# A wave beside attention spread over seventeen quads instead of fifteen

### What is the reference?

```python
x = x + attention(_layernorm(x))                 # 32 heads, causal, latent q and kv
x = x + _wkv(time_decay, time_first, _layernorm(x), ctx_2048)
x = x + ffn(_layernorm(x))                       # 8 experts, 2 chosen per token, and a shared one

# _layernorm
m = jnp.mean(x, axis=axis, keepdims=True)
v = jnp.var(x, axis=axis, keepdims=True)
return (x - m) / jnp.sqrt(v + eps)

# one step of _wkv
q = jnp.maximum(pp, ww)
e1 = jnp.exp(pp - q)
e2 = jnp.exp(ww - q)
y_t = (e1 * aa + e2 * vt) / (e1 * bb + e2)
...
# the experts' choice
routing_weights, selected = jax.lax.top_k(probs, K)
```

### What was edited?

The spread (parts 2 and 13) moves out of the end of the quad in which GpSimd raises the power (parts 1 and 12) into the next quad, after its scores; the table for the quad's end is gone. The steps that follow the first spread come one quad later, those that follow the second one two quads later than before. A wave so takes seventeen quads, and the second wave of a chunk begins at quad 19 instead of 18. The loop after attention that runs GpSimd's leftover parts is two quads longer.

```diff
--- before.py
+++ after.py
@@ -64,14 +64,13 @@
 NQ = NCH * BQ
 
 
-PE_SLOTS = {0: (0,), 1: (1,), 7: (11,), 8: (12,), 9: (14,), 10: (17,), 12: (18,)}
-PE_END_SLOTS = {1: (2,), 8: (13,)}
-DVE_MID_SLOTS = {1: (1,), 8: (12,)}
-DVE_SLOTS = {0: (0,), 1: (2,), 2: (3, 4), 3: (6,), 4: (7, 8), 5: (9,), 6: (10,), 7: (11,), 8: (13,), 9: (14,), 10: (15,),
-             12: (18,)}
-ACT_SLOTS = {1: (0,), 2: (3,), 3: (5,), 8: (11,), 9: (13,), 10: (14,), 11: (17,)}
-POOL_SLOTS = {1: (1,), 2: (3,), 3: (6,), 5: (8, 9), 8: (12,), 9: (14,), 13: (19,), 14: (20,)}
-WAVE_STARTS = (4, 18)
+PE_SLOTS = {0: (0,), 1: (1,), 2: (2,), 8: (11,), 9: (12,), 10: (13,), 11: (14,), 12: (17,), 14: (18,)}
+DVE_MID_SLOTS = {1: (1,), 9: (12,)}
+DVE_SLOTS = {0: (0,), 2: (2,), 3: (3, 4), 4: (6,), 5: (7, 8), 6: (9,), 7: (10,), 8: (11,), 10: (13,), 11: (14,),
+             12: (15,), 14: (18,)}
+ACT_SLOTS = {1: (0,), 3: (3,), 4: (5,), 9: (11,), 11: (13,), 12: (14,), 13: (17,)}
+POOL_SLOTS = {1: (1,), 3: (3,), 4: (6,), 6: (8, 9), 9: (12,), 11: (14,), 15: (19,), 16: (20,)}
+WAVE_STARTS = (4, 19)
 MCOL = 128 + 2 * QR2 + KVLR + 2 * DR
 VCOL = KVLR + D
 LEAD = 6
@@ -733,7 +732,7 @@
                 for w, part in wave_parts(POOL_SLOTS, n) if n < NQ - 2 else ():
                     pool_part(w, part)
 
-            for part in sum((wave_parts(POOL_SLOTS, n) for n in range(NQ - 2, NQ + 2)), []):
+            for part in sum((wave_parts(POOL_SLOTS, n) for n in range(NQ - 2, NQ + 4)), []):
                 pool_part(*part)
 
             def low_act(t):
@@ -1730,8 +1729,6 @@
                         project_outputs(n // BC - 1, m)
                 if 1 <= n <= NQ:
                     transpose_probs(n - 1)
-                for w, part in wave_parts(PE_END_SLOTS, n):
-                    pe_part(w, part)
                 if c == 0 and k % BC == 2:
                     absorb_outputs(k // BC)
                 if c == 0 and k % BC == 0 and k // BC + 2 < NG:
```

### What does the profiler show before the change?

The page is one execution under the profiler, slowest core; times in us unless marked ns, Lnnn a source line. Parts: engine busy times, 40 slices in busy tenths (PEclk is TensorE's granted clock), DMA queues, the critical chain, the costliest instruction groups (busy, mean ns, idle before and its releaser), DMA issues.

```text
span 1059.4 us, 17349 instructions
## 1 busy us (share of the span) xinstructions
PE 932.8 (88%) x5249; PEld 705.9 (67%) x5249; DVE 692.2 (65%) x1432; ACT 497.5 (47%) x1691; POOL 565.7 (53%) x537
## 2 busy tenths in 40 slices
PE   5999699999998988998987999898978879988992
PEld 3668567767666766776765667676746657768982
DVE  1155756666679779769779767878645685544543
ACT  1312255555554564554554556455446364335550
POOL 1102444555566586676567577667538854423441
PEclk9987799999998999998999999899898989999995
DMA  9994256665543344342432453342112212113327
GB/s 286 271 263 126 64 150 208 195 184 163 154 127 85 97 131 117 101 131 80 128 106 80 115 177 103 102 134 69 45 41 79 78 31 70 51 51 111 111 82 247
DMA packets 79353, 130.95 MB, mean 124 GB/s; under 512 B 10624, under 2 KB 47936, under 8 KB 79264
## 3 DMA queue, kind: packets, MB, share of 16 engines
q1 hardware_dynamic: 62800, 82.76, 28.0%
q0 software_dynamic: 16464, 47.10, 14.3%
HBM read 71.98 MB, written 41.06 MB: 107 GB/s over the span
## 4 chain that ended last, share of the span: by engine, by line
PE 42%; POOL 20%; issue 15%; DVE 14%; ACT 4%; DMA 4%; SPq 0%; POOLq 0%; DVEq 0%; ACTq 0%
PE ps L1424 38%; POOL qa L642 7%; POOL p L647 4%; DMA qs<-qt 3%; PE ps L1542 2%; DVE qt L859 2%; DVE nmax L865 2%; ACT p L1273 1%; DVE ps L1099 1%; POOL hs L692 1%; POOL wo L714 1%; POOL actl L743 1%; DVE qa L856 1%; POOL e2b L668 1%; PE ps L1833 1%
## 5 line engine op out<-in xcount | busy, mean ns | idle before, releaser
L647 POOL TENSOR_TENSOR p<-p,pinv 128x512 f32<-128x512 f32 x128 | 133.0, 1039 | 205.1 <-DVE pinv L872 204.8
L1273 ACT ACTIVATE p<-ps,nmax 128x128 f32<-128x128 f32 x512 | 180.8, 367 | 113.9 <-DVE nmax L865 111.7
L642 POOL TENSOR_TENSOR qa<-qa,qs 128x512 f32<-128x512 f32 x128 | 163.3, 1276 | 49.0 <-DMA qs<-qt 48.9
L1424 PEld LDWEIGHTS ps<-ka,qa 128*128 128x128 f32 x1024 | 139.8, 198 | 3.6
L1424 PE MATMUL ps<-ka,qa 128*128 128x128 f32 x1024 | 138.5, 280 | 0.0
L1287 ACT ACTIVATE oTh<-ps 128x256 fp32r<-128x256 f32 x128 | 49.1, 384 | 188.3 <-PE ps L1424 188.3
L1424 PE MATMUL ps<-qn1h,mw 128*128 128x512 f32 x256 | 115.5, 451 | 9.6 <-DVE mw L779 6.5
L856 DVE TENSOR_TENSOR qa<-ps,rope 128x512 f32<-128x512 f32 x128 | 87.3, 682 | 51.5 <-PE ps L1424 51.0
L1424 PE MATMUL ps<-pT,ckv 128*64 128x256 f32 x512 | 86.0, 415 | 30.4 <-ACT pT L1280 30.1
L1273 ACT ACTIVATION_READ_ACCUMULATOR p<-ps,nmax 128x1 f32 x512 | 105.0, 205 | 0.0
L1424 PE MATMUL ps<-oTh,wo 128*128 128x512 f32 x256 | 100.6, 434 | 1.7 <-DVE oTl L877 0.9
(11 more groups left out here) (233 smaller groups left out, 1971.1 us busy)
## 6 DMA issues: line engine op xcount, KB each, us to landing
mw<-mws POOLq DMA_DIRECT2D x24, 1024.0 KB, 5.6
hs<-hrow SPq DMA_DIRECT2D x64, 258.0 KB, 7.9
qs<-qt SPq DMA_DIRECT2D x256, 64.0 KB
wo<-wos POOLq DMA_DIRECT2D x24, 512.0 KB, 4.0
mws<-mw SPq DMA_DIRECT2D x8, 1024.0 KB, 8.1
raw_m<-in_head SPq DMA_DIRECT2D x8, 896.0 KB, 6.2
raw_v<-in_head SPq DMA_DIRECT2D x8, 640.0 KB, 6.2
rows<-hs SPq DMA_DIRECT2D x39, 129.0 KB, 2.1
```

The costliest lines, as they stand in the source:

```text
L642: pool.tensor_tensor(query, query, qs[:, job % 2, :], ALU.subtract).then_inc(q_set, 1)
L647: pool.tensor_tensor(p[:, n % 3, :, :], p[:, n % 3, :, :], pinv[:, n % 3, :].unsqueeze(2).to_broadcast([128, HG, S]), ALU.mult).then_inc(s ...
L1273: last = act.activation(p[:, n % 3, hd, :], bank(S_BANK + n % 2)[:, hd * S:hd * S + S], ACT.Exp, bias=nmax[:, n % 2, hd:hd + 1], accum_out ...
L1424: return pe.matmul(out, lhsT, rhs, start=start, stop=stop, **kw)
```

### How fast was the old version?

| | |
|---|---|
| time, median of 3 runs | 1061.02 us (1060.37 to 1061.55) |
| the profiled execution | 1061.23 us, its span 1059.4 us |
| TensorE busy (PE) | 932.8 us, 88% |
| VectorE busy (DVE) | 692.2 us, 65% |
| ScalarE busy (ACT) | 497.5 us, 47% |
| GpSimd busy (POOL) | 565.7 us, 53% |
| chain that ended last | PE 42%, POOL 20%, issue 15%, DVE 14% |

### What happened to the run time?

Change in run time: -1.3%.

The changed kernel takes 1046.83 us (1044.98 to 1049.76, 4 runs), the kernel before 1060.69 us beside it: ratio 0.9872, 95% interval 0.9847 to 0.9896. It is 13.9 us faster. The forecast was 1055.5 us, 5.5 us faster.

What follows compares the result with a forecast made beforehand. No engine alone sets the pace at 300 to 780 us, but TensorE's stops are seldom made up. About 7.8 us of TensorE plus 2 us via VectorE, less 4 us, gives 6 us gained; forecast 1055.5 us, range 1049 to 1062.

Steps and rivals of the forecast that it cites:

- the side: Whole kernel: faster 0.68, within 0.2% 0.18, slower 0.14.
- TensorE's stop at its own length, 7.8 us: Attention with a wave beside it: TensorE's ten stops at the spread, 7.8 us in all, go away.
- 2 us for what VectorE passes on: Attention with a wave: 2 us gained on top of TensorE's 7.8 us, passed on by VectorE.
- 4 us for later steps: Loss: 2 us for the last wave ending nearer attention's end, 2 us for a second wave following sooner.
- 8.7 and 5.1 us of VectorE waiting at the spread: VectorE, multiplying by the spread, stops 8.7 and 5.1 us, delaying the next quad's reciprocals; these should go.
- TensorE's 29.4 us of waiting for transposed probabilities: Attention with a wave: VectorE's stops delay reciprocals and so the transposed probabilities, for which TensorE waits 29.4 us.
- Neither engine should wait: At the spread one quad later, 4 to 6 us, the deviations are long there; TensorE and VectorE should not wait.
- 2 us for closely following waves: Loss of 2 us where a second wave begins one quad after its predecessor's places instead of two.
- the strongest way to a slower time: Shifted steps meet heavy quads, VectorE's queue delays scaling, the choice lengthens the drain after 770 us: 1065 us; slower 0.14.
- the last wave's later end: End of attention: last wave's 3.1 us choice, row copy and places come two quads nearer the end; 2 us lost.

### Why the prediction had the side right and the size wrong

**The main cause.** In these kernels GpSimd raises a wave's variances to a power, which gives the inverse deviations of a layer norm, and TensorE spreads them over the partitions with four small matmuls. At the end of the quad in which GpSimd raises the power, the spread made TensorE stop, with the next quad's queries behind it, since in the traces the matmuls run in the order of the program. Moving the spread behind the next scores took the stop away. With every other step where the change puts it, and GpSimd's power ahead of the older wave's scatters, the spread in the power's quad took 1060.65 us and the spread one quad later 1043.48 us: 17.2 us for its place alone. With that order on GpSimd and the spread in the power's quad the new positions gave the time of the kernel before, ratio 1.0006 (0.9978 to 1.0034). So those positions by themselves bring nothing that shows, and the measured 13.9 us hang on the spread's new place. With the change as it is and only the spread put back, the kernel took 1071.78 us, slower than before; there the power collides with two scatters, and in the profiled execution TensorE's granted clock in the stretch with waves was 0.93 instead of 0.96.

**The step that failed: the price of a stop.** The prediction priced TensorE's stop at its own length, 7.8 us, added 2 us for what VectorE passes on, took off 4 us for later steps, which makes 5.8 us, and forecast 5.5 us. With the spread's place alone undone, 10.1 us of stops made the stretch with waves 16.7 us longer, 1.65 us for each us of stop. The rest is the loop of the quads: the stop, and the spread's own time behind it, delay the queries, so VectorE's idle time before them rose from 16.5 to 32.0 us, and TensorE's wait for the transposed probabilities rose from 34.8 to 40.8 us. At that rate the 7.8 us of the kernel before are an estimate of 12.9 us; for the 4.8 us that went away, since 3.0 us of waits stayed, it is 7.9 us. The stop's price alone need not make up the 13.9 us.

**VectorE's own stops at the spread were no separate item that shows.** The prediction named 8.7 and 5.1 us of VectorE waiting at the spread. They went away. But with the spread put back it made no difference that shows whether VectorE used it in the same quad (1071.53 us) or one quad later (1071.78 us): in the second case it waited for the next queries instead. The prediction also hung TensorE's 29.4 us of waiting for transposed probabilities on these stops; after the change that wait was not shorter but 33.3 us in the stretch with waves.

**"Neither engine should wait" held only in part.** Three waits of 1.0 us remained, one in each second wave: a start at quad 19 puts the power behind two row scatters of the older wave on GpSimd (about 1 us each). The prediction allowed 2 us for closely following waves without naming this collision. What the three waits cost is open: without them the kernel took 1043.48 us, but its interval overlaps that of the change and the stretch was the same within 0.5 us.

**Waits that the new positions removed were put at nothing.** The prediction saw in the shifted steps only a loss, and the strongest way to a slower time. They changed which waits there are: in the kernel before TensorE waited 8.6 us for queries that GpSimd had not finished and 3.5 us for the wave's addition to x; after the change it does neither in that stretch. These were not in the sum. With the old order of norms and only the starts moved to quads 5 and 20 the kernel was 0.3% faster (0.0 to 0.6%). With the change moved by one more quad in two chunks it took 1052.10 us, a ratio of 0.9938 (0.9915 to 0.9960) where the change has 0.9872 (0.9847 to 0.9896). How stops and positions share the 13.9 us cannot be told as two terms: at the new positions a spread in the power's quad brought 10.1 us of stops where the old ones had 7.8 us, and the waits for queries did not come back.

**The end cost no more than allowed.** 2 us were allowed for the last wave's later end. From the last quad's scaling to the end the kernel took 283.8 us instead of 279.5 us, but 3.4 of these 4.3 us are busy time of TensorE that stood ahead of that point before. TensorE's idle time there grew by 0.9 us, with a new wait of 1.43 us for the last wave's choice of experts.

### What carries over to other kernels?

An instruction that waits in an in-order queue can cost more than its own wait, here 1.65 us for each us: look at what the other engines need next from that queue, and count their idle time too. Where a producer's result is due within a pass, let the consumer stand after the next pass's independent work. When steps of a periodic schedule move, list which parts of different chains now meet in the same slot of each queue; here a power met two scatters of about 1 us each.

### What did the runs show of the hardware?

A short stop can go with a fall of the clock. In the run with GpSimd's power ahead of the older wave's scatters and the spread back in the power's quad, matmuls of 512 columns took 0.63 us behind a stop of 0.84 us, instead of 0.39 us. The windows of the two runs, with the granted clock third from the end; first the spread back, then the spread later:

```profile
474.00:480.00 6.00, 5.16 (x25) 3.89 (x24) 0.70 (x3) 2.17 (x10) 3.47 (x4) 0.72 0.62 192
```

```profile
468.00:480.00 12.00, 11.98 (x78) 8.96 (x76) 8.70 (x18) 7.08 (x28) 6.41 (x7) 1.00 0.53 156
```

A granted clock of 0.72 is a mixture of 2.4 and 1.2 GHz: with the spread back it was 1.00 up to 474 us and 0.50 from 475.3 to 478 us. Ahead of the stop TensorE had run eight matmuls of one column (1.05 us) and two short groups of 0.65 and 0.66 us. The Trainium skill, "TensorE: Matmul & The Clock Gate", Part 1, says that the gate lowers the clock by how busy TensorE has lately been. This trace agrees here (0.72 around the stop, 1.00 without it), but not every stop did it: at the 1.22 us stop of the kernel before at 309.38 us, behind the same work, the next matmuls of 512 columns took 0.39 to 0.47 us. At its 1.36 us stop at 475.73 us the clock did fall:

```profile
476.00:478.00 2.00, 2.00 (x7) 1.74 (x8) 0.98 (x3) 0.32 (x2) 0.00 (x0) 0.50 0.92 330
```

The clock explains little of the measured gain: the stretch had 0.96 before and after.
